# An eight-layer kernel: attention whose scores are computed twice, with the row maxima found on four row groups

## The chip, the cores and the metric

One core of a Trainium2 chip runs the whole program in one launch. The metric is the device time in microseconds, the lower the better. Engines are TensorE (PE), VectorE (DVE), ScalarE (ACT), GpSimd (POOL) and the DMA queue of SyncE (SP).

## The reference

The input x is 8 sequences of 128 tokens with 128 features, the context has the same shape, all in fp32. Eight layers each add their result to x: attention over the context, a mixture of experts, attention, a quantised gated layer, a recurrent layer, a mixture of experts, attention, a ternary layer with a convolution. The change concerns the three attention layers (0, 2 and 6), which this text calls attention 0, 1 and 2 ("layer 0, 1, 2" in the prediction). What each computes, in short:

```
xn = (x - mean(x)) / sqrt(var(x) + 1e-5)
q = xn @ Wq + bq ; k = ctx @ Wk + bk ; v = ctx @ Wv + bv     # 16 heads of 8; only attention 0 has bq, bk, bv
s = (q_h @ k_h.T) / sqrt(8)                                   # per sequence and head, 128 x 128
p = exp(s - max_row(s)) ; o_h = (p @ v_h) / sum_row(p)
x = x + concat(o_h) @ Wo + bo                                 # attention 1 has no bo
```

## The kernel before

A tile is one sequence: 128 tokens by 128 features, eight of them. Keys and values of all tiles are made once per attention layer (setup_k, setup_v); tile by tile follows the rest. The tile is normalised on VectorE (norm_x), turned on TensorE (xt, L1651), multiplied by Wq (q, L1656), and ScalarE copies both out of PSUM. GpSimd makes the masked keys: for each strip of four heads a copy of the 128 x 128 keys in four versions, each zero outside one head (L472), so one product with all 128 rows gives the scores of four heads, [query, 4 x 128 keys] (scores, L1665). VectorE takes the row maxima of such a strip (L1393) and subtracts them (L1395), ScalarE takes the exp (L651), TensorE turns the four blocks (turn, L1672), ScalarE copies them (L656), and four products with values placed at the head's columns, 72 wide with a column of ones for the sum, give the raw output (pv, L1684). ScalarE copies it (L662), TensorE turns it back (back, L1695), VectorE divides by the sums (norm_o, L1404 and L1406), TensorE turns it again (ot, L1703), ScalarE copies (L668), and the output product (y, L1708, in attention 0 and 2 with a one-row product for the bias, L1710) is added to x on VectorE (L962), which then takes the statistics for the next layer. GpSimd makes rstd from them (L413 to L416).

A tile has four strips. Each engine runs the same loop written out by hand (body in each engine's attention): on TensorE the scores run two strips ahead, P@V one strip behind, the x transpose and q product of the next tile stand in the second and third strip, and back, ot and y of the tile before in strips two to four. Engines meet through semaphores only: wait_ge before an instruction, then_inc on the one that ends. Tile 0 and tile 7 stand outside a loop of three turns with two tiles each. Each fp32 product is two instructions on TensorE in the trace (x2), a transpose is one. y(t) is the output product of tile t.

Between the layers the same engines run the mixture of experts: up and down products (L1810, L1811, L1834), a spread of the routing weights over all rows with 24 or 48 rows in bf16 (L1823). keep_warm is a run of products without use (L1560).

## Time and profile before

| what | value |
|---|---|
| device time, median of 3 runs | 580.42 us (580.36 to 582.28) |
| the profiled execution | 579.31 us, span 577.5 us |
| granted clock of TensorE, mean | 0.936 |
| busy, share of the span: TensorE | 505.8 us, 88% |
| TensorE weight loads | 351.1 us, 61% |
| VectorE | 368.9 us, 64% |
| ScalarE | 277.2 us, 48% |
| GpSimd | 234.8 us, 41% |

Matmuls are pipelined: the duration of one runs past the start of the next, so the time a run of them takes is read from start to start. A line "x8" of the timeline holds eight instructions and the time from the first start to the last end. Idle time of an engine that is not the bottleneck costs nothing.

### The profile page before, as it was taken

How to read it: one execution, taken by the hardware profiler on the slowest of the kernel's cores; microseconds unless marked ns; L12 is line 12 of the kernel's file. 1: busy time of each engine (PE TensorE's matmuls, PEld its weight loads, DVE VectorE, ACT ScalarE, POOL GpSimd, SP SyncE). 2: the span in 40 equal slices, each digit the busy share in tenths (PEclk: the TensorE clock that was granted, in tenths of full speed). 3: DMA queues.
4: the chain of work that ended last, by engine and by line, in shares of the span. 5: the costliest groups of instructions: out<-in, count | busy, mean ns of one | idle time of the engine just before them, and what ended most of it. 6: DMA issues, size and time to landing. Idle time of an engine off the chain costs nothing. (4 is left out here: it accounts for less than half of the span.)

```text
span 577.5 us, 9764 instructions
## 1 busy us (share of the span) xinstructions
PE 505.8 (88%) x2840; PEld 351.1 (61%) x2840; DVE 368.9 (64%) x926; ACT 277.2 (48%) x560; POOL 234.8 (41%) x353
## 2 busy tenths in 40 slices
PE   6999999879889999686596898769999899999876
PEld 4577777645567777653595454435555577777433
DVE  4267767355777767647964478884253676767864
ACT  3165555463355656347323454333333465554576
POOL 4663544124663554401504167641346544461300
PEclk9599999999999999988799799976999999999996
DMA  7700000000000000000000000000000000000001
GB/s 200 198 3 1 0 0 0 1 2 1 0 2 1 0 0 0 2 1 1 1 1 0 1 1 0 1 1 1 0 0 2 1 1 1 0 0 1 1 1 37
DMA packets 16342, 6.69 MB, mean 12 GB/s; under 512 B 7836, under 2 KB 16180, under 8 KB 16308
## 3 DMA queue, kind: packets, MB, share of 16 engines
q1 hardware_dynamic: 16308, 6.28, 4.1%
q8 instruction: 17, 0.28, 0.2%
q14 instruction: 17, 0.14, 0.1%
HBM read 5.75 MB, written 0.52 MB: 11 GB/s over the span
## 5 line engine op out<-in xcount | busy, mean ns | idle before, releaser
L1393 DVE TENSOR_REDUCE row_max<-bank 128x4 f32<-128x512 f32 x96 | 65.9, 686 | 65.5 <-PE bank L1665 61.2
L1665 PE MATMUL bank<-arena,q_feat 128*128 128x512 f32 x192 | 100.9, 618 | 0.3 <-DVE arena L1395 0.3
L1684 PE MATMUL bank<-arena,v_placed 128*72 128x128 f32 x768 | 99.8, 273 | 0.0
L472 POOL TENSOR_TENSOR arena<-k_feat,headmask 128x512 f32<-128x512 f32 x96 | 97.6, 1043 | 1.9 <-issue 1.9
L651 ACT ACTIVATE arena<-arena 128x512 f32<-128x512 f32 x96 | 60.5, 630 | 58.1 <-DVE arena L1395 57.9
L1684 PEld LDWEIGHTS bank<-arena,v_placed 128*72 128x72 f32 x768 | 86.6, 143 | 0.7
L1672 PEld LDWEIGHTS bank<-ident,arena 128*128 128x128 f32 x384 | 47.5, 142 | 37.0 <-issue 34.6
L1395 DVE TENSOR_TENSOR arena<-bank,row_max 128x512 f32<-128x512 f32 x96 | 66.4, 691 | 3.3
L656 ACT ACTIVATE arena<-bank 128x512 f32<-128x512 f32 x96 | 56.7, 591 | 22.1 <-PE bank L1672 21.3
L413 POOL TENSOR_TENSOR var_eps<-mean_var,eps_col 128x1 f32<-128x1 f32 x32 | 6.1, 190 | 137.5 <-DVE mean_var L957 125.5
L1672 PE MATMUL bank<-ident,arena 128*128 128x128 f32 x384 | 57.9, 274 | 0.0
L505 POOL TENSOR_TENSOR arena<-arena 128x512 f32<-128x512 f32 x24 | 32.2, 1344 | 55.5 <-DVE arena L1497 31.8
L1497 DVE TENSOR_TENSOR arena<-arena,bank 128x512 f32<-128x512 f32 x24 | 16.3, 687 | 39.2 <-ACT arena L732 32.7
L732 ACT ACTIVATE arena<-bank 128x512 f32<-128x512 f32 x28 | 16.7, 597 | 50.9 <-PE bank L1811 50.9
L1665 PEld LDWEIGHTS bank<-arena,q_feat 128*128 128x128 f32 x192 | 29.9, 194 | 11.7 <-issue 9.8
L1834 PEld LDWEIGHTS bank<-w_down,arena 128*128 128x128 f32 x224 | 28.8, 198 | 7.6 <-issue 7.6
L1810 PE MATMUL bank<-xn_group_feat,w_gate 128*128 128x512 f32 x56 | 33.2, 679 | 0.0
L1834 PE MATMUL bank<-w_down,arena 128*128 128x128 f32 x224 | 33.0, 292 | 0.0
L1811 PE MATMUL bank<-xn_group_feat,w_up 128*128 128x512 f32 x56 | 31.6, 648 | 0.0
L823 ACT ACTIVATE arena<-bank,a_tok 128x128 f32<-128x128 f32 x64 | 18.2, 368 | 19.2 <-PE bank L1962 18.7
L1560 PE MATMUL bank<-ident 128*128 128x128 f32 x168 | 22.8, 298 | 2.2 <-POOL warm L402 2.1
L1560 PEld LDWEIGHTS bank<-ident 128*128 128x128 f32 x168 | 22.0, 214 | 2.4 <-POOL warm L402 2.1
(296 smaller groups left out, 860.2 us busy)
## 6 DMA issues: line engine op xcount, KB each, us to landing
x_res<-in_x_dram SPq DMA_DIRECT2D x2, 256.0 KB, 3.2
ctx_tok<-in_ctx_dram SPq DMA_DIRECT2D x1, 512.0 KB, 5.4
t_nat<-in_L_ffn_w_dram SPq DMA_DIRECT2D x2, 256.0 KB
w_gate<-in_L_ffn_Wg_dram SPq DMA_DIRECT2D x1, 512.0 KB, 3.7
w_up<-in_L_ffn_Wu_dram SPq DMA_DIRECT2D x1, 512.0 KB, 4.0
w_down<-in_L_ffn_Wd_dram SPq DMA_DIRECT2D x1, 512.0 KB, 4.0
w_gate<-in_L_ffn_w_gate_dram SPq DMA_DIRECT2D x1, 256.0 KB, 2.7
w_up<-in_L_ffn_w_up_dram SPq DMA_DIRECT2D x1, 256.0 KB, 3.0
```

What stands on the lines that cost most here:

```text
L472: g.tensor_tensor(KM[:, k, st], kt, headmask[:, 4 * st:4 * st + 4].unsqueeze(2).to_broadcast([P, 4, P]), ALU.mult).then_inc(S["kv_ready"], 1)
L505: g.tensor_tensor(H[:, Q % 2, :], HU[:, r % 2, :], WB[:, r % 2, :], ALU.mult).then_inc(S["h_ready"], 1)
L651: s.activation(PR[:, b], DS[:, b], ACT.Exp, scale=ATT_SCALE).then_inc(S["exp_done"], 1)
L656: s.activation(flat(PTs[:, b]), PT[b][:, :], ACT.Copy).then_inc(S["pt_evac"], 1)
L1393: steps.mark(v.tensor_reduce(mx[:, b, :], sc, AX.X, ALU.max))
L1395: v.tensor_tensor(DS[:, b], sc, mx[:, b, :].unsqueeze(2).to_broadcast([P, 4, P]), ALU.subtract).then_inc(S["scores_read"], 1)
L1560: mm(bank[:, 0:P], ident[:, :], ident[:, :], start=True, stop=True)
L1665: mm(SC[st % 2][:, :], QT[:, k, :], KM[:, k, st].rearrange("p j k -> p (j k)"), start=True, stop=True).then_inc(S["s_done"], 1)
L1672: last = tr(PT[b][:, j * P:(j + 1) * P], PR[:, b, j, :], ident[:, :])
L1684: last = mm(OB[0:72, gr * P:(gr + 1) * P], VM[:, k, gr, 72 * h:72 * h + 72], PTs[:, st % 2, j, :], start=(h == 0), stop=(h == 7))
L1810: mm(SC[Q % 2][:, :], Wg[m.m][:, c * P:(c + 1) * P], XT[:, gq, :], start=True, stop=True)
L1834: last = mm(yb[:, t * P:(t + 1) * P], H[:, Q % 2, t * P:(t + 1) * P], Wd[m.m][:, c, :], start=(c == 0 and t == 0), stop=(c == m.routed), s ...
```

## The change

The scores are computed twice. First, as before, with the queries on the output rows, but for the maxima alone: the 128 feature rows are four strips of 32 rows (four heads each), the masked keys are made once (hm4), and four products each read one strip's 32 rows and write a bank of their own. VectorE takes all 16 maxima of a row in two reductions over two banks each and writes them beside the queries, which ScalarE copied, token by token, into q_tok_max. Two transposes turn queries and maxima to feature rows. VectorE multiplies by a block mask (q_blocks), in attention 0 with the bias of q, so that in each 64-row half one strip holds the queries of four heads and the other strip the maxima. GpSimd prepares keys whose other strip is -1 (keys_by_side). Then two portions of two products, on 64 rows each, give scores minus maxima, already with the keys on the output rows. ScalarE takes the exp of 1024 elements at once into the probabilities (L651 and the copy L656 become one), and P@V is 16 products of 32 output rows in four column strips. The transposes of the probabilities and the subtraction on VectorE are gone.

x is normalised two tiles ahead, ot and y run two tiles behind, two tiles stand outside the loop on each side. The value bias is folded into the output bias with one product at the start, and GpSimd adds the output bias to x. x and the context are loaded in two halves each, half of the context is turned later. Constants of the mixture layers are made later, the statistics of tiles 4 to 7 ahead of attention 1 and 2 are taken within its first body, and the key and value products for attention 1 stand between the last steps of attention 0.

In the steady loop TensorE before has per strip a product for scores (L1665), four transposes (L1672) and four products with values (L1684), all on 128 rows; from the loop's start:

```order
L1665 MATMUL bank<-arena,q_feat 128x512
L1670 REGISTER_ALU
L1672 MATMUL bank<-ident,arena 128x128 x4
L1680 REGISTER_ALU
L1684 MATMUL bank<-arena,v_placed 72x128 x4
L1663 REGISTER_ALU
L1664 REGISTER_ALU
L1665 MATMUL bank<-arena,q_feat 128x512
L1672 MATMUL bank<-ident,arena 128x128 x4
L1649 REGISTER_ALU
L1650 REGISTER_ALU
L1651 MATMUL bank<-ident,xn 128x128
```

Over its four strips that is 4 score products, 16 transposes and 16 products with values. After, one whole tile of the loop; bank_nat is scores for the maxima, bank_skq transposed scores minus maxima, q_tok_max queries and maxima by token:

```order
L1800 MATMUL bank<-ident,q_tok_max 128x128 x2
L1842 MATMUL bank<-ident,o_norm 128x128
L1789 MATMUL bank_nat<-arena,q_feat 128x512 x4
L1847 MATMUL bank<-w_att,o_feat 128x128
...
L1773 MATMUL bank<-ident,xn 128x128
...
L1812 MATMUL bank_skq<-arena 128x512 x2
...
L1827 MATMUL bank<-arena,v_placed 32x128 x8
...
L1778 MATMUL bank<-xn_feat,w_att 128x128
L1779 MATMUL bank<-w_att,xn_feat 128x128
L1836 MATMUL bank<-ident,o_raw 128x128 x2
...
L1812 MATMUL bank_skq<-arena 128x512 x2
```

The 16 transposes are gone, the score products come in groups of four and two times two on 32 and 64 rows, the products with values stand in one run of 16.

The order on VectorE in the steady loop of attention 0:

```order
L1498 SCALAR_TENSOR_TENSOR arena<-bank,b_q_even,block_mask 128x512
L1498 SCALAR_TENSOR_TENSOR arena<-bank,b_q_odd,block_mask 128x512
...
L1521 TENSOR_TENSOR x_res<-x_res,bank 128x128
...
L1487 TENSOR_REDUCE q_tok_max<-bank_nat 128x2x4 x2
...
L1028 BN_STATS bn_stat<-x_res 128x6
...
L1031 BN_AGGR mean_var<-bn_stat 128x2
```

The two subtractions and maxima per strip are gone, and the maxima of the next tile stand behind the add of y of two tiles before.

```diff
+        B = [NAT[:, 512 * i:512 * i + 512] for i in range(4)] + [SKQ[:, 512 * i:512 * i + 512] for i in range(2)]
+        B += [ctx.enter_context(nc.psum_tensor(f"bank{i}", [P, 512], FP32)) for i in (6, 7)]
         SC = [B[0], B[1]]
         PT = [B[2], B[3]]
-        OB, MX, MY, MK = B[4], B[5], B[6], B[7]
-        QB = [B[i] for i in (0, 1, 2, 3, 4, 6)]
-        dma = {n: sem(f"d_{n}") for n in ("x", "att0", "ctx", "b0", "moe0", "att1", "moe1", "att3", "wq", "lstm", "tern")}
+        OB, MK, MX, MY = B[4], B[5], B[6], B[7]
+        QB = [B[i] for i in (0, 1, 2, 3, 4, 7)]
...
-            sp.dma_start(CTX[:, :, :], A["ctx_1024"].rearrange("b t d -> t b d")).then_inc(dma["ctx"], 16)
+            def tokens(t):
...
+            def keys_by_head(a, T, off=0):
                 n, k = NT * a + T.t + off, (T.k + off) % 2
                 pool.wait_ge(S["s_done"], C + 4 * (n - 1))
                 if T.turn is not None:
                     apart(k)
-                for st in strips:
-                    kt = T.at(KT[:, a % 2], off).unsqueeze(1).to_broadcast([P, 4, P])
-                    g.tensor_tensor(KM[:, k, st], kt, headmask[:, 4 * st:4 * st + 4].unsqueeze(2).to_broadcast([P, 4, P]),
-                                    ALU.mult).then_inc(S["kv_ready"], 1)
-                if 3 not in strips:
-                    return
+                kt = T.at(KT[:, a % 2], off).unsqueeze(1).to_broadcast([P, 4, P])
+                g.tensor_tensor(KM[:, k], kt, hm4[:, :].unsqueeze(2).to_broadcast([P, 4, P]),
+                                ALU.mult).then_inc(S["km_ready"], 1)
...
+                kt = T.at(KT[:, a % 2], off).unsqueeze(1).to_broadcast([P, 2, P])
+                steps.mark(g.tensor_tensor(KL[:, k], kt, side[:, :].unsqueeze(2).to_broadcast([P, 2, P]), ALU.mult))
+                steps.settle()
+                g.tensor_tensor(KL[:, k], KL[:, k], minus_side[:, :].unsqueeze(2).to_broadcast([P, 2, P]),
+                                ALU.add).then_inc(S["kl_ready"], 1)
...
+            def output_bias(a, T):
+                pool.wait_ge(S["xn_ready"], C + NT * a + T.t + 1)
+                g.tensor_tensor(T.at(X), T.at(X), bo[:, a // 2, :], ALU.add).then_inc(S["xb_ready"], 1)
...
+                def q_tok(T, off=0):
+                    n, k = NT * a + T.t + off, (T.k + off) % 2
+                    act.wait_ge(S["qx_done"], C + n - 1)
+                    for r in range(2):
+                        last = s.activation(QN[:, k, r * P:(r + 1) * P].rearrange("p (s x) -> p s x", s=2)[:, :, 32 * r:32 * r + 32],
+                                            MX[:, 2 * P:3 * P].rearrange("p (s x) -> p s x", s=2)[:, :, 32 * r:32 * r + 32], ACT.Copy)
+                    last.then_inc(S["qn_evac"], 1)
...
+                    act.wait_ge(S["pv_done"], C + 4 * (n - 2) + 2 * r + 2)
+                    s.activation(flat(PTs[:, k, r]), SKQ[:, :], ACT.Exp, scale=ATT_SCALE).then_inc(S["exp_done"], 1)
...
+                def row_max(T, off=0):
+                    n, k = NT * a + T.t + off, (T.k + off) % 2
+                    dve.wait_ge(S["s_done"], C + 4 * n + 4)
+                    dve.wait_ge(S["qx_done"], C + n - 1)
+                    for half in range(2):
+                        top = QN[:, k, 64 * half + 32:64 * half + 224].rearrange("p (r x) -> p r x", r=2)[:, :, 0:4]
+                        sc = NAT[:, 1024 * half:1024 * half + 1024].rearrange("p (r j k) -> p r j k", r=2, j=4)
+                        last = v.tensor_reduce(top, sc, AX.X, ALU.max)
+                    last.then_inc(S["max_ready"], 1)
+                def q_blocks(T):
+                    n = NT * a + T.t
+                    dve.wait_ge(S["qx_done"], C + n + 1)
+                    dve.wait_ge(S["skq_done"], C + 4 * n)
+                    if a == 0:
+                        for r in range(2):
+                            qx = MX[:, r * P:(r + 1) * P].unsqueeze(1).to_broadcast([P, 4, P])
+                            v.scalar_tensor_tensor(QZ[:, r], qx, [bq_even, bq_odd][r][:, :], blk[:, r].unsqueeze(2).to_broadcast([P, 4, P]),
+                                                   ALU.add, ALU.mult).then_inc(S["qz_ready"], 1)
+                    else:
+                        qx = MX[:, 0:2 * P].rearrange("p (r q) -> p r q", r=2).unsqueeze(2).to_broadcast([P, 2, 4, P])
+                        v.tensor_tensor(QZ[:, :], qx, blk[:, :].unsqueeze(3).to_broadcast([P, 2, 4, P]), ALU.mult).then_inc(S["qz_ready"], 2)
...
+                def body(T):
+                    if T.has(2):
+                        norm_x(T, 2)
+                    q_blocks(T)
+                    if T.has(-2):
+                        add(T, -2)
+                    if T.has(1):
+                        row_max(T, 1)
+                    if a > 0 and T.first:
+                        stats_group(layer, 1)
+                    if T.has(-2):
+                        new_stats(T, -2)
+                    if T.has(-1):
+                        norm_o(T, -1)
...
+                def scores(T, off=0):
                     n, k = N0 + T.t + off, (T.k + off) % 2
-                    if st == 0:
-                        pe.wait_ge(S["q_evac"], C + n + 1)
-                    pe.wait_ge(S["kv_ready"], C + u + 1)
-                    pe.wait_ge(S["scores_read"], C + u - 1)
-                    mm(SC[st % 2][:, :], QT[:, k, :], KM[:, k, st].rearrange("p j k -> p (j k)"), start=True,
-                       stop=True).then_inc(S["s_done"], 1)
-                def turn(u, b):
-                    pe.wait_ge(S["exp_done"], C + u + 1)
-                    pe.wait_ge(S["pt_evac"], C + u - 1)
-                    for j in range(4):
-                        last = tr(PT[b][:, j * P:(j + 1) * P], PR[:, b, j, :], ident[:, :])
-                    last.then_inc(S["pt_done"], 1)
...
+                def turn(T):
+                    n, k = N0 + T.t, T.k
...
+                    pe.wait_ge(S["qn_evac"], C + n + after)
+                    for r in range(2):
+                        last = tr(MX[:, r * P:(r + 1) * P], QN[:, k, r * P:(r + 1) * P], ident[:, :])
+                    last.then_inc(S["qx_done"], 1)
...
+                        mm(B[4 + i][:, :], KL[rows, k, r], QZ[rows, r].rearrange("p j q -> p (j q)"), start=True,
+                           stop=True).then_inc(S["skq_done"], 1)
...
+                def pv(T, r, off=0):
                     n, k = N0 + T.t + off, (T.k + off) % 2
...
-                    last.then_inc(S["pv_done"], 1)
+                        if a == 0 and T.turn is None and T.t + off == 0:
+                            pe.wait_ge(su_evac, 7)
+                        else:
+                            pe.wait_ge(x_new, NT * ATT[a] + T.t + off)
+                    for i in range(2):
+                        for c in range(4):
+                            w = 128 * i + 32 * c
+                            last = mm(MY[32 * c:32 * c + 32, r * P:(r + 1) * P], VM[:, k, r, w:w + 32], PTs[:, k, r, 4 * i + c, :],
+                                      start=(r == 0 and i == 0), stop=(i == 1), skip_group_check=True)
+                        last.then_inc(S["pv_done"], 1)
...
-                        turn(u, st % 2)
-                        if st == 1 and not T.last:
-                            xt(T, 1)
-                        if st > 0:
-                            pv(T, u - 1, st - 1)
-                        elif not T.first:
-                            pv(T, u - 1, 3, -1)
-                        if st == 2:
-                            ahead()
-                        if st == 1 and not T.first:
-                            back(T, -1)
-                        if st == 2 and not T.first:
-                            ot(T, -1)
-                        if st == 3 and not T.first:
-                            y(T, -1)
+                    turn(T)
+                    if T.has(-2):
+                        ot(T, -2)
+                    if T.has(1):
+                        scores(T, 1)
+                    if T.has(-2):
+                        y(T, -2)
+                    if T.has(2):
+                        xt(T, 2)
+                    shifted(T, 0)
+                    if a == 0 and T.first:
+                        setup_v(0, 0)
+                    if T.has(-1):
+                        pv(T, 0, -1)
+                        pv(T, 1, -1)
+                    if T.has(2):
+                        q(T, 2)
+                    if T.has(-1):
+                        back(T, -1)
+                    shifted(T, 1)
+                    if a == 0 and T.first:
+                        setup_v(0, 1)
```

## Rows read from the trace of the kernel before

**Rows 1.** The page: busy tenths of TensorE and its granted clock, 40 slices

```profile
PE   6999999879889999686596898769999899999876
...
PEclk9599999999999999988799799976999999999996
```

**Rows 2.** Windows: TensorE, its weight loads, VectorE, ScalarE, GpSimd busy (x instructions), clock

```profile
46.12:97.29 51.17, 51.17 (x332) 38.88 (x331) 37.16 (x81) 28.51 (x61) 26.27 (x45) 1.00 0.00 0
177.63:227.00 49.37, 48.88 (x322) 37.04 (x321) 36.37 (x81) 28.64 (x61) 26.23 (x45) 1.00 0.00 0
470.65:521.91 51.26, 51.26 (x332) 38.88 (x331) 37.01 (x81) 28.53 (x61) 26.23 (x45) 1.00 0.00 0
```

**Rows 3.** Timeline of TensorE, output products (start, us, line, shape, instructions)

```profile
97.29 0.39 PE L1708 MATMUL bank<-w_att,o_feat 128*128 128x128 f32 x2
...
227.00 0.39 PE L1708 MATMUL bank<-w_att,o_feat 128*128 128x128 f32 x2
```

**Rows 4.** Timeline of TensorE, layer 0 at 98 us and layer 1 at 197 us

```profile
98.98 0.60 PE L1672 MATMUL bank<-ident,arena 128*128 128x128 f32 x4
...
197.43 0.39 PE L1708 MATMUL bank<-w_att,o_feat 128*128 128x128 f32 x2
197.65 1.02 PE L1665 MATMUL bank<-arena,q_feat 128*128 128x512 f32 x2
198.51 0.60 PE L1672 MATMUL bank<-ident,arena 128*128 128x128 f32 x4
198.94 1.04 PE L1684 MATMUL bank<-arena,v_placed 128*72 128x128 f32 x8
```

**Rows 5.** Timeline of TensorE: spread of 24 rows, down product, bf16 products

```profile
140.41 1.02 PE L1811 MATMUL bank<-xn_group_feat,w_up 128*128 128x512 f32 x2
...
142.67 1.02 PE L1810 MATMUL bank<-xn_group_feat,w_gate 128*128 128x512 f32 x2
...
153.96 1.06 PE L1834 MATMUL bank<-w_down,arena 128*128 128x128 f32 x8
...
540.34 1.03 PE L2025 MATMUL bank<-arena,t_feat 128*128 128x512 bf16 x4
```

**Rows 6.** Groups of VectorE (busy us, mean ns | idle before)

```profile
L1393 DVE TENSOR_REDUCE row_max<-bank 128x4 f32<-128x512 f32 x96 | 65.9, 686 | 65.5 <-PE bank L1665 61.2 <-issue 3.4
...
L1092 DVE TENSOR_REDUCE chunk_max<-arena 128x1 f32<-128x1024 f32 x6 | 7.1, 1214 | 6.6 <-ACT arena L767 6.5
...
L988 DVE TENSOR_SCALAR xn<-x_res,mean,rstd 128x128 f32 x18 | 13.5, 750 | 0.1
...
L1406 DVE TENSOR_TENSOR o_norm<-bank,rden 128x128 f32<-128x128 f32 x24 | 7.0, 291 | 0.8
```

**Rows 7.** Groups of ScalarE: a read of 1024 elements

```profile
L784 ACT ACTIVATE arena<-arena,magic_col 128x1024 f32<-128x1024 f32 x3 | 3.4, 1149 | 0.1
```

**Rows 8.** Groups of GpSimd: the masks of the keys

```profile
L472 POOL TENSOR_TENSOR arena<-k_feat,headmask 128x512 f32<-128x512 f32 x96 | 97.6, 1043 | 1.9 <-issue 1.9
```

**Rows 9.** Timeline: start of layer 0, and the last down product before layer 1

```profile
9.46 0.33 DVE L988 TENSOR_SCALAR xn<-x_res,mean,rstd 128x128 f32<-128x128 f32 x1
...
10.28 2.22 DVE L1534 MEMSET v_placed<- 128x2592 f32 x1 [0.49 <-issue]
...
24.90 3.78 PE L1665 MATMUL bank<-arena,q_feat 128*128 128x512 f32 x4
...
155.71 1.05 PE L1834 MATMUL bank<-w_down,arena 128*128 128x128 f32 x8
```

**Rows 10.** Timeline: last adds of the three layers; TensorE behind layer 0

```profile
111.21 2.05 PE L1590 MATMUL bank<-w_att,ctx_feat 128*128 128x128 f32 x16
...
111.32 0.29 DVE L962 TENSOR_TENSOR x_res<-x_res,bank 128x128 f32<-128x128 f32 x1 [2.08 <-PE bank L1710]
...
113.95 0.66 PE L1776 MATMUL bank<-ident,xn_all 128*128 128x128 f32 x4 [0.69 <-ACT v_tok L593]
...
238.70 0.29 DVE L962 TENSOR_TENSOR x_res<-x_res,bank 128x128 f32<-128x128 f32 x1 [1.28 <-PE bank L1708]
...
534.89 0.29 DVE L962 TENSOR_TENSOR x_res<-x_res,bank 128x128 f32<-128x128 f32 x1 [1.69 <-PE bank L1710]
```

More of the change, by code:

```diff
@@ L68, in at, with has @@
         return v[:, self.turn, self.place]
+    def has(self, off):
+        return self.turn is not None or 0 <= self.t + off < NT
 def tiles(eng, body, steps=None, per=0, lead=1):
@@ L459, in late_constants @@
                                 pattern=[[0, 4], [1, P]], channel_multiplier=-1).then_inc(consts, 1)
-            def keys_values(a, T, off=0, strips=range(4)):
-                if a > 0 and 0 in strips and T.first:
-                    pool.wait_ge(su_evac, [7, 12, 19][a])
+                moe_constants(moes[1])
+            def keys_by_head(a, T, off=0):
                 n, k = NT * a + T.t + off, (T.k + off) % 2
@@ L491, in attention @@
-                if a == 0:
-                    pool.wait_ge(su_evac, 4)
-                    keys_values(a, Tile(0, first=True))
-                tiles(pool, body, steps, 4)
+                    if T.has(2):
+                        keys_by_head(a, T, 2)
+                    if T.has(1):
+                        keys_by_side(a, T, 1)
+                        if a == 0 and T.first:
+                            values(a, T)
+                        values(a, T, 1)
+                    if a != 1:
+                        output_bias(a, T)
@@ new lines, in body @@
+                    if T.has(-2):
+                        rstd_of(ATT[a] + 1, T, -2)
+                    if a > 0 and T.first:
+                        rstd_group(ATT[a], 1)
+                if a == 0:
+                    pool.wait_ge(dve_const, 4)
+                    pool.wait_ge(su_evac, 3)
+                    keys_by_head(a, Tile(0, first=True))
+                    keys_by_side(a, Tile(0, first=True))
+                    keys_by_head(a, Tile(0, first=True), 1)
+                tiles(pool, body, steps, 6, lead=2)
@@ L507, in moe @@
                         rstd_group(m.layer + 1, 0)
-                    if q >= 2 * m.chunks - 5 and q < 2 * m.chunks - 1:
-                        keys_values(m.m + 1, Tile(0, first=True), strips=[q - (2 * m.chunks - 5)])
-                rstd_group(m.layer + 1, 1)
+                    if q == 2 * m.chunks - 5:
+                        pool.wait_ge(su_evac, [12, 19][m.m])
+                        keys_by_head(m.m + 1, Tile(0))
+                    elif q == 2 * m.chunks - 4:
+                        keys_by_side(m.m + 1, Tile(0))
+                    elif q == 2 * m.chunks - 3:
+                        keys_by_head(m.m + 1, Tile(0), 1)
+                    elif q == 2 * m.chunks - 2:
+                        values(m.m + 1, Tile(0))
             def quantised():
@@ L695, in run @@
+                    if a == 0:
+                        evac(flat(KT[:, 0, 4:8]), bias=bqk[:, 1:2])
+                    tiles(act, body, lead=2)
+                    if a == 0:
+                        setup_weights_1()
+                    ot(Tile(6))
+                    if a == 0:
+                        setup_keys(1, "k", 0)
                     oraw(Tile(7))
                     if a == 0:
-                        setup_weights_1()
-                        setup_keys(1, "k", 0)
+                        setup_keys(1, "k", 1)
+                        setup_keys(1, "v", 0)
@@ L1426, in first, with begin @@
                 def first():
                     norm_x(Tile(0))
-                def begin():
-                    strip(4 * NT * a, 0)
-                    strip(4 * NT * a + 1, 1)
+                def begin(last_add):
+                    norm_x(Tile(0), 1)
+                    last_add()
+                    row_max(Tile(0))
                 def run(next_layer):
-                    tiles(dve, lambda T: body(T, next_layer), steps, 2 * 6)
+                    tiles(dve, body, steps, 2 * 2, lead=2)
+                    next_layer()
+                    add(Tile(6))
+                    new_stats(Tile(6))
@@ new lines, in scores @@
+                    for i in range(4):
+                        rows = slice(32 * i, 32 * i + 32)
+                        mm(B[i][:, :], QT[rows, k, :], KM[rows, k].rearrange("p j k -> p (j k)"), start=True,
+                           stop=True).then_inc(S["s_done"], 1)
+                def turn(T):
+                    n, k = N0 + T.t, T.k
+                    pe.wait_ge(S["max_ready"], C + n + 1)
+                    after = 2 if T.has(1) else 1
+                    pe.wait_ge(S["q_evac"], C + n + after)
+                    pe.wait_ge(S["qn_evac"], C + n + after)
+                    for r in range(2):
+                        last = tr(MX[:, r * P:(r + 1) * P], QN[:, k, r * P:(r + 1) * P], ident[:, :])
+                    last.then_inc(S["qx_done"], 1)
```

390 lines of the change are left out of this document (206 added, 184 removed).

## The prediction

> **What bounds the kernel now.** I read the page first. In the row of TensorE three groups of slices stand at 9 tenths, the three attention layers, and the granted clock beneath them is 9 of 10 [rows 1]. The windows between the first and the sixth output product of each layer say it plainly: TensorE is busy for all of 51.17 us (five tiles) in layer 0, for 48.88 of 49.37 in layer 1 and for all of 51.26 in layer 2, at granted clock 1.00, while VectorE does 37, ScalarE 28 and GpSimd 26 us [rows 2]. So a tile costs 10.23 us in layers 0 and 2 and 9.87 in layer 1, and TensorE sets it. The windows begin and end where y(0) and y(5) start; two of these starts stand in [rows 3].
>
> What these 9.87 us are is read from starts, since matmuls overlap their own ends. A 512-column product is two instructions and takes 0.86 us from start to start (197.65 to 198.51), so 0.427 per instruction; four transposes 0.43 (198.51 to 198.94), 0.107 each; in the four P@V products the eight instructions stand (1.04 - 0.27) / 7 = 0.11 apart, 0.87 in all [rows 4]. Per tile: scores 4 x 0.86 = 3.42, turning the probabilities 4 x 0.43 = 1.71, P@V 4 x 0.86 = 3.42, x transpose 0.11, q 0.21, back 0.12, o transpose 0.11, y 0.21: 9.31. The other 0.56 are small waits and seams. Layers 0 and 2 add the bias row.
>
> **The change, part by part.**
>
> *Scores for the maxima.* One 512-column product per 32-row strip in place of one per four heads with all 128 rows: 4 products, 8 instructions as before. They sit in four row groups and write four banks, so they may overlap. Nothing in this trace runs on two row groups at once, so I bound it: no overlap 8 x 0.427 = 3.42 (rows as they stand), full overlap 2 x 0.427 = 0.85. An fp32 product is two instructions next to each other on the same rows (x2 in [rows 4]), and the second must wait for the first. If TensorE starts matmuls in program order, the first instruction of group 1 can start only beside the second of group 0, so only neighbours overlap: five steps, 2.13 us. I take that.
> The Trainium skill, "TensorE: Matmul & The Clock Gate", Part 3 (Packing small matmuls), states both halves: tiles in distinct row groups run concurrently, and matmuls start and end in strict order; it gives 3.07x for four row groups with 512 columns. By the order rule this kernel's pairs give 3.42 to 2.13, by the 3.07x it would be 1.11 us. No row here shows either.
>
> *Transposed scores.* Four 512-column products on two row groups, in two portions parted by an exp: 2 x (4 x 0.427) = 3.42 without overlap, 2 x 0.85 = 1.71 with full overlap, by neighbours 2 x 3 x 0.427 = 2.56. Taken: 2.56.
>
> *P@V.* 16 products of 32 output rows, 32 instructions of 0.107: none 3.42, full (four column groups) 0.86, neighbours 17 x 0.107 = 1.82. Taken: 1.82.
>
> *The rest of TensorE.* Turning 8 strips of probabilities (16 transposes, 1.71) becomes turning q and maxima (2, 0.21). q is made twice (0.43), back 0.21, x, o and y 0.43. In all 1.28. Sum: 1.28 + 2.13 + 2.56 + 1.82 = 7.79.
>
> *Seams between shapes.* Steady order: 128-row work, scores (32-row groups), y and x transpose (128), transposed scores (64), P@V (32 columns), q and back (128), transposed scores (64), 128 again: seven changes of shape. The trace has such seams: with the 1-row bias product, start of y to start of the turn is 98.98 - 97.29 = 1.69 us [rows 3, 4]; without it 198.51 - 197.43 = 1.08. Of the 0.61, 0.21 is the bias product, so 0.20 per seam. The 24-row spread between a 0.86 and a 0.89 product: 142.67 - 140.41 = 2.26, less 0.22 for its own 512 bf16 columns ((1.03 - 0.38) / 3), leaves 0.29, so 0.15 per seam [rows 5]. I take 0.17: 7 x 0.17 = 1.2.
> The Trainium skill, "TensorEngine Tiling (Array Packing)", Key Properties, says that changing the tiling mode drains TensorE; by that rule, the trace agrees, at 0.15 to 0.20 us. It is the rule that speaks against this change: without it the tile were 8.0.
> With 0.2 for waits: **9.2 us a tile**, against 10.23 and 9.87.
>
> *VectorE.* The maxima read 1024 elements twice (a reduction of 1024 is 1.214: 2.43), the masking of the turned q 1024 elements (by the same slope 1.22), x up to 0.75, and add, statistics, reciprocal and division, as before, 1.4 in all (four operations of about the division's 0.29 and small ones): 5.8 us [rows 6]. Below 9.2, so it is hidden; it is the cover that goes first if TensorE gets much quicker.
> *ScalarE.* Four exp and four copies of 512 elements become two exp of 1024 (1.15 for such a read [rows 7]); with six small copies 4 us at most, hidden.
> *GpSimd.* Four masks of 1.043 become one [rows 8], plus keys by side in two half-size operations (by the same rate 0.55 each), values, bias and rstd, about 3.7 us, hidden.
>
> *Does the order hide the latencies?* From the turn at 0: q masked by 1.7, scores of the next tile on TensorE until 2.7, y and x transpose until 3.2, transposed scores 3.4 to 4.7, exp until 5.9, P@V of the tile before 4.9 to 6.7 and q until 7.3, back 7.5, second half 7.7 to 9.0. The maxima of the next tile need scores (2.7) and the add behind y (3.6) and end at 6.1, long before the turn at 9.2. x is normalised two tiles ahead, its rstd tiles old. So no wait ends last but TensorE's own.
>
> *Five steady tiles.* From y(0), now issued in body 2, to y(5) in body 7: 4 x 9.2, body 6 without x and q (8.5), and body 7 has no scores ahead of y (-2.3): 43.0. Before 51.17 (layer 0), 49.37 (layer 1), 51.26 (layer 2). Gain 8.2, 6.4, 8.3.
>
> *Heads.* The pipeline is deeper. Layer 1 before: last down product ends 156.60, y(0) at 177.63 [rows 2, 9]. After: it ends at 155.75, since no scores stand ahead of it; scores 2.3, maxima 2.55, body 0 7.1 (its second half waits for exp: 4.4 + 1.25 + 1.45), body 1 8.9, y 3.1 into body 2: 179.7, so 2.1 lost. Layer 2 the same, 2.1. Layer 0: before, the scores at 24.90 still run at half clock, 1.2 GHz (four instructions in 3.78 us) [rows 9]. After, there are no bias products and half the context ahead, but VectorE has eleven small constants (0.2 each) and two memsets (1672 columns, by 2592 in 2.22 us 1.4) ahead of x, which before started at 9.46 [rows 9]: x at 13.3, four steps of 0.4 to the scores at 15.1, these at half clock 4.5, maxima 2.6, body 0 with the value products 10, body 1 9, y 3.1: y(0) at 44.3 against 46.12, 1.8 gained.
>
> *Tails.* From y(5) to the last add before: 14.3, 12.0 and 13.3 us [rows 2, 10]. After: the rest of body 7 is 0.17 + 1.28 + 0.17 + 1.82 + 0.38 + 0.17 + 1.28 = 5.3, then exp 1.2, half of P@V 1.0, o_raw 0.55, back 0.4, division 0.75, o 0.35, copy 0.4, y 0.4, add 0.4: 10.7. Gain 3.6, 1.3 and 2.2 (layer 2 has 0.4 more transposes). In layer 0 the value products of layer 1 stood behind the last y (111.21) and the next stage began at 113.95 [rows 10]; they now stand inside the chain: 2.4 more.
>
> **Sum.** Layer 0: 1.8 + 8.2 + 6.0 = 16.0. Layer 1: -2.1 + 6.4 + 1.3 = 5.6. Layer 2: -2.1 + 8.3 + 2.2 = 8.4. In all 30.0. The profiled execution took 579.31 us: 549.3. The median of the runs is 1.1 above it (580.42), so **550 us**. No other stage is touched but in its banks.
>
> **Rivals.**
> *A: the pairs overlap fully.* If the instructions of all groups run side by side, TensorE's sum is 1.28 + 0.85 + 1.71 + 0.86 = 4.70, with seams 6.1; VectorE's 5.8 and the chain then share the bound, say 6.4. 24 tiles x 2.8 = 67 less: 483 us. For it: nothing in the rows forbids it. Against: two instructions of one product share their rows.
> *B: the column groups don't overlap.* P@V stays at 3.42: 24 x 1.6 = 38 more, 588 us, slower than before. Place: P@V, 32 short instructions, each with a weight load; the price decides from the point where an instruction of 32 output rows still takes its own 0.107 us. The gain of the other parts is 30, so it turns from 1.25 us a tile on. For it: the weight loads share all 128 rows. Against: weight loads of 72 columns already hide here beside 0.107.
> *C: nothing overlaps.* 1.28 + 3 x 3.42 = 11.5, 3.75 more a tile: 24 x 3.75 = 90, 640 us. The change then doesn't do what it says.
> *D: the clock.* TensorE could be granted half its clock in attention, as in part of the slices in the middle, where it idled (7 and 8 tenths [rows 1]); 7.8 us a tile then double: over 700 us. Against: here it has no gaps.
>
> **Chances.** Neighbours overlap 0.50 (535 to 566: seams of 0.1 to 0.3, waits 0 to 0.5 a tile). Between this and A 0.08, A 0.15, between this and B 0.06, B 0.11, C 0.07, D 0.03. A measurement of this kernel tells 0.5% from no change. Faster 0.74, the same 0.03, slower 0.23. The range holds A and what lies below B: 482 to 580.
>
> **What would show it.** In the profile after: the four score products' starts, eight instructions within 2.13 us (0.85 under A, 3.42 under C); 32 P@V instructions within 1.82 (3.42 under B); y to y 9.2 us in each layer; VectorE busy about 29 of 46 us there; granted clock 1.00. I'm wrong if y to y is below 8 or above 10, or if the row of waits in attention is headed by TensorE waiting for q_tok_max, arena or exp.

## The result, and the profile after

The changed kernel takes 505.72 us (504.28 to 508.85) against 581.35 of the kernel before on the same chip, a ratio of 0.869 with the interval 0.8621 to 0.8759. The forecast was 550 us. Run again later beside more runs of before it gave 502.03 us against 581.04, ratio 0.8616 (0.8577 to 0.8656). The medians are of all runs, the ratios leave out those over 1.5% above the fastest of the same kernel. So 75 us went, where 30 were expected: the sign and the place were right, the size was not. The profiled execution took 504.91 us, 74.4 less than the 579.31 of before, and that difference is what is divided up below.

The page first: TensorE, its granted clock and VectorE in 40 slices, the same view as [rows 1].

```profile
span 503.1 us, 8758 instructions
...
PE   6799988798799875648976978759999889977965
...
DVE  4468863657878646798535588774236478765864
...
PEclk8699999899999998976987999875999999995986
```

TensorE still stands at 9 tenths in attention, but no longer without a break, and VectorE rose to 8 there. The windows from y(0) to y(5) of each attention layer answer to [rows 2]; the columns are the length, then busy time (instructions) of TensorE, its weight loads, VectorE, ScalarE and GpSimd, then the granted clock:

```profile
38.13:70.27 32.14, 30.14 (x292) 15.03 (x288) 26.21 (x59) 16.07 (x36) 17.41 (x49) 1.00 0.00 1
141.95:173.83 31.88, 30.00 (x292) 15.03 (x288) 25.98 (x54) 15.73 (x36) 15.06 (x43) 1.00 0.00 1
415.19:446.79 31.60, 29.80 (x292) 15.03 (x288) 25.32 (x54) 15.72 (x36) 17.42 (x49) 1.00 0.01 2
```

Five tiles take 32 us where the forecast had 43.0 and before 51.17, 49.37 and 51.26 [rows 2]. The clock is 1.00 in all three, so nothing of this is the clock. VectorE is busy for 26 of the 32 us; the forecast said 29 of 46, so its own work was priced well and its cover got thin. One tile of TensorE's timeline (start, us, line, shape, instructions), to be read from start to start:

```profile
37.06 1.14 PE L1789 MATMUL bank_nat<-arena,q_feat 32*128 32x512 f32 x8
38.13 0.49 PE L1847 MATMUL bank<-w_att,o_feat 128*128 128x128 f32 x2
38.64 0.33 PE L1773 MATMUL bank<-ident,xn 128*128 128x128 f32 x1
38.93 1.13 PE L1812 MATMUL bank_skq<-arena 64*128 64x512 f32 x4
39.99 1.08 PE L1827 MATMUL bank<-arena,v_placed 128*32 128x128 f32 x32
41.00 0.49 PE L1778 MATMUL bank<-xn_feat,w_att 128*128 128x128 f32 x2
41.33 0.39 PE L1779 MATMUL bank<-w_att,xn_feat 128*128 128x128 f32 x2
41.58 0.44 PE L1836 MATMUL bank<-ident,o_raw 128*128 128x128 f32 x2
41.95 1.13 PE L1812 MATMUL bank_skq<-arena 64*128 64x512 f32 x4
43.01 0.44 PE L1800 MATMUL bank<-ident,q_tok_max 128*128 128x128 f32 x2
43.28 0.27 PE L1842 MATMUL bank<-ident,o_norm 128*128 128x128 f32 x1
43.48 1.14 PE L1789 MATMUL bank_nat<-arena,q_feat 32*128 32x512 f32 x8
44.55 0.49 PE L1847 MATMUL bank<-w_att,o_feat 128*128 128x128 f32 x2
```

A tile is 44.55 - 38.13 = 6.42 us. The eight instructions of the scores on four row groups (L1789) take 38.13 - 37.06 = 1.07, those of each half of the transposed scores on two groups (L1812) 39.99 - 38.93 = 1.06, the 32 of P@V on four column groups (L1827) 41.00 - 39.99 = 1.01. With two, two and eight instructions one after another their own times would be 0.85, 0.85 and 0.86 (0.427 and 0.107 each, [rows 4]); what is over, 0.15 to 0.22, is the seam. The sum of TensorE's own work is then the 4.70 that rival A had, and 1.7 of the 6.42 are seams and small waits (1.2 and 0.2 forecast).

That the groups run together can be seen within one set of eight, in windows of some tens of ns that count only the instructions of the line L1789 running in them (TensorE's, then its weight loads):

```profile
37.05:37.07 0.02, 0.01 (x2) 0.01 (x2) 1.00 0.00 0
37.08:37.10 0.02, 0.02 (x4) 0.02 (x4) 1.00 0.00 0
37.45:37.50 0.05, 0.05 (x4) 0.00 (x0) 1.00 0.00 0
37.53:37.60 0.07, 0.07 (x5) 0.00 (x0) 1.00 0.00 0
```

At 37.08 four instructions are under way, within 0.02 us of the start. Each product has two, so these four are the first ones of all four groups (were they two pairs, the set would last 1.7): the second instruction of group 0, which waits for its rows, does not hold back the first of group 1. Until 37.50 there are still four, and the fifth starts between 37.53 and 37.60, half a us behind the first ones.

**Where the 74.4 us come from.** The five-tile stretches give 19.0 + 17.5 + 19.7 = 56.2 (22.9 forecast). The heads give 8.0 in layer 0 (y(0) at 38.13 against 46.12) and 4.0 each in layers 1 and 2 (17.0 from the end of the last down product to y(0), before 177.63 - 156.60 = 21.0 [rows 2, 9]): 16.0, where 2.4 were to be lost. The tails give 1.8, 0.5 and -0.5 (14.3 to 12.6, 12.0 to 11.5, 13.3 to 13.8, from y(5) to the end of the last add), and 2.4 as layer 1's value products no longer stand behind layer 0: 4.2, where 9.5 were forecast. That is 76.4; the other stages account for the rest, -2: 0.5 more gained between layers 0 and 1, 2.3 lost between the end of layer 1 and the end of the last down product of layer 2 (212.9 us, before 210.6), 0.2 lost behind layer 2. Most of the 2.3 us is one stretch at half clock, 16 products with the same shapes in both kernels (first the changed one, then before):

```profile
254.62 3.63 PE L2017 MATMUL bank<-xn_group_feat,gate_feat 128*72 128x128 f32 x16 [0.69 <-ACT xn_group_feat L880]
258.09 0.60 PE L2084 MATMUL bank_skq<-ident,xn_all 128*128 128x128 f32 x4
```

```profile
307.37 1.97 PE L1875 MATMUL bank<-xn_group_feat,gate_feat 128*72 128x128 f32 x16 [0.69 <-ACT xn_group_feat L805]
309.17 0.60 PE L1942 MATMUL bank<-ident,xn_all 128*128 128x128 f32 x4
```

They take 3.47 us from start to start, before 1.80. TensorE had waited 2.14 and 0.69 us ahead of them, before 2.15 and 0.69; why the clock was lower in the one and not in the other is open.

### The profile page after: what moved, and what is told of

Its sections match the earlier page's. It is cut to its first block and busy times, and to the rows that moved or that the text cites. A ratio compares the mean times of both kernels' runs of the same rounds, so it can differ in the third digit from the quotient of the medians.

```text
span 503.1 us, 8758 instructions
## 1 busy us (share of the span) xinstructions
PE 416.6 (83%) x2693; PEld 245.3 (49%) x2698; DVE 323.4 (64%) x828; ACT 220.9 (44%) x464; POOL 203.7 (40%) x376
## 3 DMA queue, kind: packets, MB, share of 16 engines
HBM read 5.88 MB, written 0.52 MB: 13 GB/s over the span
## 5 line engine op out<-in xcount | busy, mean ns | idle before, releaser
L719 ACT ACTIVATE arena<-bank_skq 128x1024 f32<-128x1024 f32 x48 | 49.1, 1024 | 50.1 <-PE bank_skq L1812 50.1
L1487 DVE TENSOR_REDUCE q_tok_max<-bank_nat 128x8 f32<-128x1024 f32 x48 | 56.3, 1215 | 4.7 <-PE bank_nat L1789 4.7
L1812 PE MATMUL bank_skq<-arena 64*128 64x512 f32 x192 | 54.2, 640 | 1.2 <-ACT arena L719 1.2
L1955 PE MATMUL bank_nat<-xn_group_feat,w_gate 128*128 128x512 f32 x56 | 33.0, 676 | 0.0
L1956 PE MATMUL bank_nat<-xn_group_feat,w_up 128*128 128x512 f32 x56 | 32.2, 659 | 0.0
L490 POOL TENSOR_TENSOR arena<-k_feat,headmask 128x512 f32<-128x512 f32 x24 | 26.1, 1087 | 13.1 <-PE bank_nat L1789 11.0
L1827 PEld LDWEIGHTS bank<-arena,v_placed 128*32 128x32 f32 x768 | 20.2, 112 | 18.7 <-issue 16.4
L1789 PE MATMUL bank_nat<-arena,q_feat 32*128 32x512 f32 x192 | 28.3, 660 | 0.5 <-ACT q_feat L701 0.5
L1827 PE MATMUL bank<-arena,v_placed 128*32 128x128 f32 x768 | 26.8, 282 | 1.6 <-DVE x_res L1521 1.6
L1502 DVE TENSOR_TENSOR arena<-bank,block_mask 128x1024 f32<-128x1024 f32 x16 | 19.5, 1222 | 8.0 <-PE bank L1800 7.3
L593 POOL TENSOR_TENSOR arena<-xn_group_feat,headmask 128x512 f32<-128x512 f32 x16 | 16.8, 1070 | 17.5 <-PE bank_nat L2113 12.1
L1685 PE MATMUL bank_nat<-ident 128*128 128x128 f32 x148 | 20.4, 302 | 2.3 <-POOL warm L424 2.3
```

Of the source, the lines that this page charges most:

```text
L490: g.tensor_tensor(KM[:, k], kt, hm4[:, :].unsqueeze(2).to_broadcast([P, 4, P]), ALU.mult).then_inc(S["km_ready"], 1)
L719: s.activation(flat(PTs[:, k, r]), SKQ[:, :], ACT.Exp, scale=ATT_SCALE).then_inc(S["exp_done"], 1)
L1487: last = v.tensor_reduce(top, sc, AX.X, ALU.max)
L1502: v.tensor_tensor(QZ[:, :], qx, blk[:, :].unsqueeze(3).to_broadcast([P, 2, 4, P]), ALU.mult).then_inc(S["qz_ready"], 2)
L1685: mm(bank[:, 0:P], ident[:, :], ident[:, :], start=True, stop=True)
L1789: mm(B[i][:, :], QT[rows, k, :], KM[rows, k].rearrange("p j k -> p (j k)"), start=True, stop=True).then_inc(S["s_done"], 1)
```

## Experiments

Two theories stood after the result. *Full overlap*: products in different row or column groups run side by side, whatever stands between them in program order, and the price of a set is that of its longest group. *Something else got cheaper*: the new shapes are cheap in themselves, and the groups count for little.

**One row group for the scores.** All four products of a set read rows 0 to 31.

```
-                        rows = slice(32 * i, 32 * i + 32)
+                        rows = slice(0, 32)
```

> The four products for the maxima all read rows 0 to 31, so they share one row group; shapes, counts and order stay (the maxima are those of the first strip). Theory 1 (row groups run side by side, a group's own instructions one after another): the eight instructions take 8 x 0.427 = 3.42 us in place of the 0.85 seen, 2.56 more a tile, 24 tiles, 61: 560 to 567 us. Theory 2 (the gain of the change is not the overlap but the dropped transposes and subtractions): within 3 us of 506.

Measured 611.91 us (607.18 to 616.64), far above. The window from y(0) to y(5) of layer 0 and the timeline of TensorE:

```profile
56.60:104.88 48.28, 46.92 (x288) 22.45 (x288) 25.34 (x58) 16.37 (x36) 17.33 (x48) 0.83 0.00 1
```

```profile
63.16 3.77 PE L1789 MATMUL bank_nat<-arena,q_feat 32*128 32x512 f32 x8
66.87 0.80 PE L1847 MATMUL bank<-w_att,o_feat 128*128 128x128 f32 x2
...
67.81 2.08 PE L1812 MATMUL bank_skq<-arena 64*128 64x512 f32 x4
69.82 1.93 PE L1827 MATMUL bank<-arena,v_placed 128*32 128x128 f32 x32
...
74.89 3.70 PE L1789 MATMUL bank_nat<-arena,q_feat 32*128 32x512 f32 x8
78.52 0.49 PE L1847 MATMUL bank<-w_att,o_feat 128*128 128x128 f32 x2
```

At the full clock a set takes 78.52 - 74.89 = 3.63 us, against 1.07: 2.56 a tile, 61 in 24 tiles. That is the price of full overlap, and the second theory falls: the shape alone saves nothing. The other 45 us go with the clock. Right behind the set at 63.16 the following products take nearly twice their time (P@V 1.93, at the full clock 1.08), and the granted clock from 67.81 to 71.68 is 0.50, the lower of the two levels, 1.2 GHz; the mean of the execution is 0.837, in the changed kernel 0.913. The share of the span that this takes, 0.163 x 605 = 99 against 0.087 x 503 = 44, is 55 us more. That is over the 45 that are missing, so the longer sets cost less than their 61: a longer tile also hides waits, as the next run shows. TensorE had been busy throughout. Neither theory had expected this.

**Two row groups for the scores.**

```
-                        rows = slice(32 * i, 32 * i + 32)
+                        rows = slice(32 * (i % 2), 32 * (i % 2) + 32)
```

> The four products for the maxima share two row groups, two in each (the maxima of two strips are those of the other two). Theory (a group works off its own instructions, groups side by side): 4 x 0.427 = 1.71 us in place of 0.85, 24 tiles, 20 more: 524 to 528 us. If the granted clock falls as it did with one group (0.837 over the span), 530 to 550.

Measured 528.53 us (527.26 to 529.79), ratio 0.9088 (0.9034 to 0.9142).

```profile
41.01:74.85 33.84, 32.50 (x289) 16.17 (x288) 25.08 (x58) 16.07 (x36) 17.58 (x48) 1.00 0.00 1
```

```profile
46.08 1.99 PE L1789 MATMUL bank_nat<-arena,q_feat 32*128 32x512 f32 x8
48.00 0.49 PE L1847 MATMUL bank<-w_att,o_feat 128*128 128x128 f32 x2
```

A set takes 48.00 - 46.08 = 1.92, that is four times 0.427 and a seam. With one, two and four groups the sets take 3.63, 1.92 and 1.07; less a seam of 0.21 each is half of the one before. In the window four sets cost 4 x 0.85 = 3.4 more, yet it is only 1.7 longer, since y to y is now an even 6.99 us for four tiles and the waits behind y and the x transpose, 0.28 in the tile shown above, vanish. So even at 6.4 us a tile some of the time was a wait and not TensorE's work.

**One row group for the transposed scores.**

```
-                        rows = slice(64 * i, 64 * i + 64)
+                        rows = slice(0, 64)
```

> Both products of each portion of the transposed scores read rows 0 to 63 (half the heads are then computed twice, the others not). Theory 1: 4 x 0.427 = 1.71 us a portion in place of 0.85, 48 portions, 41 more: 540 to 547 us, and ScalarE's exp follows later. Theory 2: within 3 us of 506.

Measured 565.55 us (555.79 to 575.3). In the profiled execution of 555.79 us:

```profile
41.30:81.35 40.05, 38.70 (x291) 18.69 (x287) 26.39 (x59) 16.22 (x36) 17.34 (x49) 1.00 0.00 1
```

```profile
42.14 1.98 PE L1812 MATMUL bank_skq<-arena 64*128 64x512 f32 x4
44.04 1.08 PE L1827 MATMUL bank<-arena,v_placed 128*32 128x128 f32 x32
```

Each half takes 1.90 against 1.06 and the window is 7.9 us longer, where 8.5 was expected; here the clock stays at 1.00. Over 24 tiles that is 41. The time misses the expected one by some 10 us or more; the mean clock of 0.899 takes 0.101 x 554 = 56 of the span, 12 more than in the changed kernel, all of it outside these windows. One place where it fell is the end of layer 2, right behind y(5) at 491.84:

```profile
491.84:516.00 24.16, 20.94 (x120) 12.43 (x121) 11.32 (x38) 6.36 (x12) 5.16 (x12) 0.58 0.00 1
```

The transposed scores at 498.29, still on one row group, take 3.71 us to the next start where those above took 1.90, so they run at half clock; in the changed kernel the 24.16 us from y(5) on have 0.79. TensorE had waited 0.80 us just ahead of y(5), and as long in the changed kernel (0.84). Why the clock fell here is open, and two runs 20 us apart bound it poorly.

**One column group for P@V.**

```
-                            last = mm(MY[32 * c:32 * c + 32, r * P:(r + 1) * P], ...
+                            last = mm(MY[0:32, r * P:(r + 1) * P], ...
```

> All 16 products with values of a tile write output rows 0 to 31, so they share one column group (outputs of the other rows are left out). Theory 1: 32 x 0.107 = 3.42 us in place of 0.86, 2.56 more a tile: 560 to 567 us. Theory 2: within 3 us of 506.

Measured 565.18 us (565.01 to 565.36), ratio 0.9743 (0.9619 to 0.9866), as expected.

```profile
40.00:84.97 44.97, 42.99 (x291) 28.00 (x287) 26.22 (x59) 16.50 (x36) 17.41 (x49) 1.00 0.00 1
```

```profile
41.86 3.68 PE L1827 MATMUL bank<-arena,v_placed 128*32 128x128 f32 x32
45.47 0.49 PE L1778 MATMUL bank<-xn_feat,w_att 128*128 128x128 f32 x2
```

The 32 instructions take 3.61 us instead of 1.01, and the window grows by 12.8, five times 2.6. This is rival B made true, and the weight loads show why it was worth fearing: they are busy for 28.00 us of the window, in the changed kernel for 15.03. Weight loads for different column groups overlap as well.

**P@V in the order of its columns.** The two products of a column group, four instructions, now stand next to each other; the two semaphore increments of a portion go behind its second and its fourth column group.

```
-                    for i in range(2):
-                        for c in range(4):
+                    for c in range(4):
+                        for i in range(2):
```

> The 16 products with values are issued column group by column group: both products of group 0, then both of group 1 and so on, for each portion; the result is the same. Theory 1a (each group takes its own instructions as they come, also past one that waits in another group): unchanged, 504 to 508 us, P@V 1.0 us a tile. Theory 1b (matmuls start in program order and only neighbours in different groups overlap): 25 steps of 0.107 = 2.7 us in place of 0.86, 44 more: 545 to 550 us.

Measured 504.39 us (504.29 to 504.49), ratio 0.8695 (0.8585 to 0.8805): no change. In its timeline the 32 instructions take 1.05 us from start to start:

```profile
39.79 1.12 PE L1827 MATMUL bank<-arena,v_placed 128*32 128x128 f32 x32
40.84 0.49 PE L1778 MATMUL bank<-xn_feat,w_att 128*128 128x128 f32 x2
```

This was the direct test of the step that failed. If an instruction could start only beside its neighbour in program order, four in a row on one column group would have to hold up the next group. They don't. The instructions here are short ones on column groups; for the row groups the same is seen in the four at 37.08.

**All three sets on one group each.** The three edits together, rival C made true.

> The scores' products, those of the transposed scores and those of P@V each in one row and one column group, so that nothing overlaps (the rows and columns read and written are then not those that are meant, so that the output isn't the reference's). If the three serial prices add at the full clock: 505.7 + 61 (what one group for the scores cost at the full clock) + 42 (the transposed scores, from rows 0 to 64 taken twice over) + 60 (P@V) = 669 us. The first theory expects more than that, 690 to 740, since the granted clock fell in the run with the scores alone in one group; the rival, that the clock fell there by chance of that run, expects 660 to 675.

Measured 773.68 us (772.45 to 774.92), ratio 1.332 (1.3242 to 1.3398), above both.

```profile
65.90:147.71 81.81, 80.53 (x289) 43.95 (x288) 25.93 (x58) 16.50 (x36) 17.33 (x48) 0.75 0.00 0
```

```profile
103.97 5.56 PE L1827 MATMUL bank<-arena,v_placed 128*32 128x128 f32 x32
```

The window took 81.81 us at granted clock 0.75, which is 61 us of the full clock; the changed kernel's 32.14 with four sets of scores at 2.56 more, ten halves at 0.85 and five P@V at 2.6 are 64. So the prices do add, and the clock takes the rest: 0.212 x 773 = 164 us of the span, 120 more than in the changed kernel, against 105 that are missing from 669. The fall is therefore no accident of one run: of the windows from y(0) to y(5), those with the 32-row products one behind another have it, and none with the 64-row sets or P@V alone on one group. It isn't theirs alone, as the end of layer 2 with the 64-row sets shows (0.58). What brings it is open; no run here tells.

**What stands in the last 6.4 us: VectorE's order.** On VectorE of the changed kernel, with GpSimd beside it (layer 1):

```profile
153.09 1.14 DVE L1058 TENSOR_SCALAR xn<-x_res,mean,rstd 128x128 f32 x1 [0.44 <-POOL rstd L438]
153.11 1.04 POOL L490 TENSOR_TENSOR arena<-k_feat,headmask 128x512 f32<-128x512 f32 x1
...
154.15 1.21 DVE L1502 TENSOR_TENSOR arena<-bank,block_mask 128x1024 f32<-128x1024 f32 x1
...
155.42 0.33 PE L1773 MATMUL bank<-ident,xn 128*128 128x128 f32 x1 [0.35 <-DVE arena L1502]
```

The normalisation waits 0.44 us for GpSimd's rstd and stands ahead of q_blocks (L1502), for which TensorE waits 0.35. And at the end of layer 2 the quantisation for the next layer stands ahead of the add of tile 6:

```profile
450.83 1.10 DVE L1058 TENSOR_SCALAR xn_all<-x_res,mean,rstd 128x128 f32<-128x128 f32 x4
...
452.67 0.80 PE L1847 MATMUL bank<-w_att,o_feat 128*128 128x128 f32 x2 [1.06 <-ACT o_feat L731]
...
454.17 0.28 DVE L1521 TENSOR_TENSOR x_res<-x_res,bank 128x128 f32<-128x128 f32 x1
...
454.60 1.94 PE L1827 MATMUL bank<-arena,v_placed 128*32 128x128 f32 x32 [1.13 <-DVE x_res L1521]
```

P@V of tile 7 waits for this add, since both use one bank, and then runs at half clock (1.94). I moved the one, the other, and both:

```
+                    q_blocks(T)
                     if T.has(2):
                         norm_x(T, 2)
-                    q_blocks(T)
...
-                    next_layer()
                     add(Tile(6))
                     new_stats(Tile(6))
+                    next_layer()
```

(TensorE's x transpose goes behind the first half of the transposed scores with the first of them.)

> On VectorE the work for the next layer (next_layer) stands behind the add and statistics of tile 6 in place of ahead of them. In attention 2 of the changed kernel that add ended at 454.46, 1.8 us behind y of tile 6, and P@V of tile 7 waited for it, at half clock. Theory (this wait is on the path that sets the end): 2 to 3 us less, 502.5 to 504. Rival (the next layer's rounding then starts later by as much, and waits for VectorE itself): 505 to 507, no change.

> In each body VectorE normalises x two tiles ahead behind q_blocks in place of ahead of it, and TensorE turns it behind the first transposed scores. Theory (normalising takes 1.14 us beside GpSimd in place of 0.33 and holds q_blocks, for which x transpose and transposed scores wait, 0.35 to 1.1 us in some tiles): 2 to 4 us less, 502 to 504. Rival (TensorE is the bound and the add and maxima behind it now come later): the same within 1 us or up to 3 us slower.

> Both moves. If both theories hold their gains add: 4 to 7 us less than the changed kernel, 499 to 502. If only one holds, its own gain.

Measured 504.31 us (499.08 to 508.02), 503.69 (499.12 to 509.91) and 502.93 (501.72 to 504.69). The medians lie in the expected order, but closer to each other than the runs of one kernel, and the ratios (0.8642, 0.8617 and 0.8651) are in another order. So the changed kernel and the one with both moves ran again, on one chip:

> The changed kernel once more, with five rounds on one chip beside r2_both_again, since the differences between it and the kernels with moved instructions were smaller than the intervals. The theory that VectorE's order still costs (next_layer ahead of the last tiles' additions, the normalisation of x ahead of q_blocks) expects 504 to 506 us here and 2 to 3 us less in r2_both_again; the rival, that TensorE and the latency chain set the time and VectorE's order costs nothing, expects both within 1 us.

> Both moves of VectorE's instructions together (next_layer after the last additions, the normalisation of x behind q_blocks), five rounds beside r1_changed_again: 501 to 503 us if VectorE's order costs something, 504 to 506 if it does not.

Measured 502.03 (ratio 0.8616, 0.8577 to 0.8656) and 501.40 (0.864, 0.8592 to 0.8687): the same. The wait ahead of P@V did shrink, from 1.14 to 0.47 us, and y(5) to the last add of layer 2 from 13.8 to 12.9; gains of this size drown in runs that spread over 10. There is no version here that is shown to beat the changed kernel.

## Why the prediction was right or wrong

**What bounds it.** Right: TensorE set the tile before, and its sum is what fell.

**Scores, 2.13 forecast.** Wrong, this is the step that failed: "if TensorE starts matmuls in program order, the first instruction of group 1 can start only beside the second of group 0, so only neighbours overlap". Measured 1.07 with its seam, the full overlap of 0.85. The second instruction of a pair does wait for the first, but the next group starts meanwhile, as the four instructions at 37.08 show and the unchanged 504.39 us of P@V by column confirms. So the starts don't follow the order of the step, in which the second instruction of group 0 comes ahead of the first of group 1. The Trainium skill, "TensorE: Matmul & The Clock Gate", Part 3 (Packing small matmuls), gives 3.07x for four row groups with 512 columns, the figure I set aside for its order rule; taken as I took it, for the starts of single instructions, that rule does not hold in this trace, and the measurement decides. Here the factor is 3.63 / 1.07 = 3.4 with the seams in, (3.63 - 0.21) / (1.07 - 0.21) = 4.0 without. The 3.07x was at hand and deserved more than the 0.15 that rival A got.

**Transposed scores 2.56 and P@V 1.82 forecast.** The same step: measured 2 x 0.85 and 0.86 without the seams. The three together were put at 6.51 and are 3.42: this one error is 3.1 us a tile.

**The rest, 1.28, and the seams, 7 x 0.17.** Right: 0.15 to 0.22 at each set, 1.7 a tile with the small waits. The Trainium skill, "TensorEngine Tiling (Array Packing)", Key Properties, has TensorE drain at each change of tiling mode; by that rule, the trace agrees, and its price here, with the small waits, is a quarter of the 6.42 us tile.

**VectorE, ScalarE, GpSimd.** VectorE's 5.8 us a tile was 5.2, ScalarE's 4 was 3.2, GpSimd's 3.7 was 3.5. Hidden, as forecast, but VectorE barely: two waits for it and for what stands ahead on it are visible at 6.4 us a tile, and would be nothing at 9.2.

**Heads.** Wrong by 18 us in all, mostly by the same step. In layer 1 the parts were scores 2.3, maxima 2.55, body 0 7.1, body 1 8.9 and y 3.1 = 23.95; measured (starts at 124.93, 126.01, 128.63, 134.20, 140.40, 141.95) 1.08, 2.62, 5.57, 6.20 and 1.55 = 17.0. Where no overlap was assumed, in the maxima, it holds to 0.1. Layer 0 has an error of its own: the first turn of queries and maxima was put at 22.2 and came at 23.39, having waited for the keys of the other tiles 2.3 us after the maxima were there, but from it to y(0) it took 14.7 us instead of 22.1.

**Tails.** Wrong to the other side: 10.7, 10.7 and 11.1 forecast, 12.6, 11.5 and 13.8 measured, though P@V costs little more than half of what was put in. The y of these last tiles are 5.88 us apart in layers 1 and 2 (173.83 to 179.71, 446.79 to 452.67) with TensorE waiting 0.84 to 1.11 for o_feat: there the chain from exp through P@V, o_raw, division and copy sets the pace, not TensorE's sum (argued from these waits, no run parted it). Of layer 2's 13.8, the add held back by the quantisation and the half clock behind it are seen above. Layer 0's value products were moved out of its end as forecast.

**The rivals.** Rival A's mechanism is what happened. Its 6.1 to 6.4 us a tile stood: 6.42. Its 483 us did not: 24 x 2.8 gave every tile the steady gain. In the five-tile windows A has 43.0 - 5 x 2.8 = 29.0 and 31.9 were measured, about 8.6 in three layers, in part since the last tile of a window is bound by the chain and one in five waits for VectorE (6.86 us in layer 1). Of the other 14 us that A has too much, 12 are in heads and tails, which are chains of single steps and where A took 9 x 2.8 us off, and 2 in the stages between. B and C were false as they stood. The run that made B's case true has P@V at 3.42 as B had it (3.61 with its seam), and C's case came out 134 us above its 640, most of it by the clock. D never applied: 1.00 in all windows.

**The chances.** 0.50 for neighbours against 0.15 for full overlap rested on one argued rule and no row. The range from 482 to 580 held the time only because it reached to A, which was luck of the bounds and not of the step.

## What to carry to other kernels

Where small products sit in different row or column groups, price a set by its longest group, fp32 pairs included, and add about 0.2 us for each change of shape; for the column groups of P@V their order within the set made no difference. Where two rival prices of one mechanism differ by a factor and no row decides, the step is what the whole forecast rests on, and both prices belong in the middle of it. When a tile gets a third shorter, recount what was hidden: heads and tails are chains of single steps and gain less than the steady tiles.

## What the runs showed of the hardware that was not expected

- Four 32-row fp32 products of 512 columns on one row group take 3.63 us, on two 1.92, on four 1.07; the 32 instructions of 16 products with 32 output rows 3.61 on one column group, 1.01 on four, in either order (1.05).
- With 32-row products one behind another TensorE's granted clock fell while the engine was busy: window clock 0.83 with the scores alone on one group and 0.75 with all sets, against 1.00 in the windows with 64-row sets or P@V alone on one group; with the 64-row sets it was 0.58 in the 24 us behind the last of these windows.
- VectorE's normalisation of 128 x 128 took 1.14 us at 153.09, from the start to 0.08 us behind the end of GpSimd's masking at 153.11 (1.04 us), and 0.34 at 21.01. Those at 49.48 and 159.63 (1.22 us each) end 0.08 us behind such a masking too, and the one at 120.40 (1.36) behind another elementwise instruction of GpSimd; beside a copy of GpSimd, at 128.49, it took 0.34. The Trainium skill, "Advanced Engine Details and Errata", VectorE Performance Modes (Mode Summary), says that VectorE's second port is shared with GpSimd, and that GpSimd's instructions and VectorE's in a mode with two ports block each other; if the normalisation runs in such a mode, which no run here shows, the difference of 0.8 us is a wait for the port, and the four ends fit. No run here parted it from other causes.
